# Audio tower block on one core: the loads of k's stacks are begun by ScalarE instead of SyncE

## The chip, the cores and the metric

One Trainium2 chip, one core in use. The metric is the device time of one execution in microseconds (us), lower is better. One execution handles all 64 batch items.

## What is computed

For each of 64 items, x holds 750 rows of 64 features: three parts of 250 rows (origin, emap, lbp). The reference, cut to what matters:

```python
x_origin, x_emap, x_lbp = jnp.split(x, 3, axis=1)
h = cross_attn(x_origin, x_emap) + cross_attn(x_origin, x_lbp)   # 8 heads of 8, layer norm first
n = _layernorm(h)
h = h + softmax_attention(n, one head of 64, rows masked where q or k begins with 0)
n = _layernorm(h)
e = argmax(n @ router_w.T + router_b)                           # 1 of 32 experts
h = h + relu(relu(n @ W1[e] + b1[e]) @ W2[e] + b2[e])
```

In `cross_attn` q comes from the origin part, k and v from the other part (a "side", of which there are two), all after the layer norm and a linear map; the result is `softmax(q k^T / 8) v` per head, mapped by Wo.

## The kernel before

**Stages.** An item goes through eight stages, N A B C D E F G, one per iteration of the program's loop: iteration t works on stage N of item t, stage A of item t-1, and so on to G of item t-7. So a full iteration does one item's worth of work, and the time of the kernel is nearly the number of iterations times the period of one. N is the first layer norm. A makes q and k of the 8 heads ("z", three bf16 parts of it) and v. B finds each score row's maximum (`max_pair`, TensorE into `max_bank`, reduced by VectorE). C computes the scores again with the maximum taken off, and their exponentials (`exp_pair`, TensorE into `exp_bank`, ScalarE to `probs`), and `pv` multiplies with v. D finishes the first attention, E is the second attention, F and G are the experts.

**Slots.** B and C have 16 units (2 sides by 8 heads), taken two at a time: the 8 slots of an iteration. TensorE does `exp_pair` and `max_pair` for units 0, 2, ... 14, with pieces of the other stages between them; ScalarE's order has the matching exponentials, and what the diff calls slots 10 and 12 are the places behind units 10 and 12. Each engine's order is written out by hand, and engines wait for one another by semaphores.

**The stacks.** q and k of an item reach the score matmuls through DRAM. In stage A ScalarE copies z's high part out of PSUM (L707), VectorE takes the rest (`z_rest`, L896), GpSimd splits it (`z_parts`, L1056 and L1059), and SyncE stores the three parts to `zd` (L327). When that store has landed, 12 loads fill `q_stack` and `k_stack` in SBUF, in three terms for each of two halves (`par`) of the partitions: 24, 16 and 8 rows. A load of q (L296) repeats 8 rows of one part 3, 2 or 1 times; a load of k (L299) takes 24, 16 or 8 rows of both sides. All 12 raise one semaphore, `stacks_loaded`, and TensorE's first `max_pair` of the next iteration waits for all of them.

**The shifts.** The maxima found in B go to the same stacks as three more rows of q: GpSimd splits them, TensorE turns them, ScalarE copies them (`shift_take`, L685, raising `shT_taken`), SyncE stores them to `shift_parts` (L279) and, when that has landed, loads them into `q_stack` (L286). Side 0's maxima are ready in the middle of stage B's own iteration; side 1's in the next one. The first `exp_pair` of C waits for side 0's load (`shift_loaded`).

**SyncE's order.** All DMAs are begun by SyncE, whose queue holds, in an iteration: shift store and load of side 1, the two stores of z, the load of the next x, the store of y, then a wait for the stores of z, the loads of terms 0 and 1, shift store of side 0, the loads of term 2, and shift load of side 0:

```python
wait(sp, parts_stored, a * (16 * PARTS_DMAS) + 16 * PARTS_DMAS)
for term in range(2):
    load_terms(term, (k - 1) % BUFS)
...
shift_store(0, b)
...
load_terms(2, (k - 1) % BUFS)
...
shift_load(0, b, (k - 2) % BUFS)
```

The stacks have three buffers, for the stages A (being loaded), B and C (being read).

Of the kernel before, what the change touches and what calls it, by code (L numbers as in the profile page):

```python
# [18 lines left out]
SIDES = 2  # L19
UNITS = SIDES * HEADS  # L20
SLOTS = UNITS // 2
PAIRS = HEADS // 2
# [10 lines left out]
BUFS = 3  # L33
# [17 lines left out]
def audio_tower_kernel(nc, x, w65, ln_gb, w1aug, w2, b2, qk2_w, o2_w, bo2, ident, expert_rank, shift_rows, out):  # L51
    with ExitStack() as ctx:
        def sb(name, shape, dt=F32):
            return ctx.enter_context(nc.sbuf_tensor(name, shape, dt))
# [7 lines left out]
        def sem(name):  # L62
            return ctx.enter_context(nc.semaphore(name))
# [5 lines left out]
        zd = nc.dram_tensor("zd", (1 + SIDES, 3, D, NT), BF16, kind="Internal").ap()  # L69
# [5 lines left out]
        m = ctx.enter_context(nc.psum_tensor("m", [128, 3, 512], F32))  # L75
# [51 lines left out]
        k_stack = [sb(f"k_stack{i}", [128, SIDES, PAIRS, NT], BF16) for i in range(BUFS)]  # L127
# [57 lines left out]
        parts_stored = sem("parts_stored")  # L185
        stacks_loaded = sem("stacks_loaded")
# [43 lines left out]
        PARTS_DMAS, STACK_DMAS, SHIFT_LOADS = R, 12, 2  # L230

        def wait(eng, semaphore, value):
            if isinstance(value, int) and value <= 0:
                return
            eng.wait_ge(semaphore, value)
# [7 lines left out]
        def batches(t, live):  # L243
            return [t - i for i in range(DEPTH)], lambda s: s in live
# [13 lines left out]
        def weight(name):  # L258
            lo, hi = COLS[name]
            return w_sb[:, lo:hi]  # L260

        def has_next(n):
            return not (isinstance(n, int) and n + 1 == BATCH)

# [2 lines left out]
        @block.sync  # L267
        def _(sp):
            xs = x.rearrange("n (s p r) d -> n p s r d", s=3, r=R)
            ys = out.rearrange("n (p r) d -> n p r d", r=R)  # L270
            q_terms = zd[0].rearrange("a (i m g) c -> m a i (g c)", m=2, g=PAIRS)
            k_terms = zd[1:1 + SIDES].rearrange("s a (i m g) c -> m (a i) s (g c)", m=2, g=PAIRS)


            TERMS = ((0, 24, 0), (24, 16, 1), (40, 8, 2))

            def shift_store(side, batch):
                wait(sp, shT_taken[side], batch + 1)
                sp.dma_start(shift_parts[side].rearrange("m a g (r c) -> r (m a g) c", r=R),  # L279
                             sh_rows[:, side, :]).then_inc(shift_stored[side], 16)  # L280

            def shift_load(side, batch, k):
                wait(sp, shift_stored[side], batch * 16 + 16)
                for par in range(2):
                    row = 64 * par + SHIFT + 3 * side
                    sp.dma_start(q_stack[k][row:row + 3], shift_parts[side, par]).then_inc(shift_loaded[side], 16)  # L286

            def load_x(n):
                sp.dma_start(x_in[:].rearrange("p (s r) d -> p s r d", r=R),
                             xs[n] if isinstance(n, int) else xs[bass.ds(n, 1)].squeeze(0)).then_inc(x_loaded, 16)  # L290

            def load_terms(term, k):
                first, rows, part = TERMS[term]
                for par in range(2):
                    at = 64 * par + first
                    sp.dma_start(q_stack[k][at:at + rows].rearrange("p g c -> p (g c)"),  # L296
                                 q_terms[par, part].unsqueeze(0).to_broadcast([rows // DH, DH, PAIRS * NT])
                                 ).then_inc(stacks_loaded, 16)
                    sp.dma_start(k_stack[k][at:at + rows].rearrange("p s g c -> p s (g c)"),  # L299
                                 k_terms[par, 0:rows]).then_inc(stacks_loaded, 16)  # L300

            load_x(0)
            lo, hi = COLS["o1"]
            for dst, src in ((id32[:], ident), (w_sb[:], w65), (gb_sb[:], ln_gb),
                             (qk2_w_sb[:], qk2_w.rearrange("c (i j) -> c i j", i=2)), (o2_w_sb[:], o2_w),
                             (wo2[0:D, 0:D], w65[0:D, lo:hi]), (wo2[D:, 0:D], w65[0:D, lo:hi]),
                             (ob_raw[:], w65[D:D + 1, lo:hi].to_broadcast([P, D]))):
                sp.dma_start(dst, src).then_inc(first_loaded, 16)
            for dst, src in ((b2_raw[0:2 * EXPERTS], b2[0:2 * EXPERTS]), (b2_raw[2 * EXPERTS:], b2[0:2 * EXPERTS]),
                             (w1_raw[:], w1aug[0:D + 1]), (expand[0:EXPERTS], w1aug[128 - EXPERTS:]),  # L310
                             (expand[D:D + EXPERTS], w1aug[128 - EXPERTS:]),
                             (w2_sb[:], w2.rearrange("(c p) d -> p c d", p=128)), (bo2_raw[:], bo2.to_broadcast([P, D])),
                             (rank_sb[:], expert_rank.to_broadcast([P, EXPERTS]))):
                sp.dma_start(dst, src).then_inc(consts_loaded, 16)
            for i in range(BUFS):
                for par in range(2):
                    sp.dma_start(k_stack[i][64 * par + SHIFT:64 * par + KROWS], shift_rows).then_inc(consts_loaded, 16)

            def iteration(t, k, live):
                (n, a, b, c, d, e, f, g), on = batches(t, live)  # L320
                if on("C"):
                    shift_store(1, c)
                    shift_load(1, c, (k - 3) % BUFS)
                if on("A"):
                    wait(sp, z_low, a + 1)
                    for r in range(R):
                        sp.dma_start(zd[:, :, :, r * P:(r + 1) * P].rearrange("s a d c -> d (s a) c"),  # L327
                                     z_parts[D * r:D * r + D].rearrange("p s a c -> p (s a) c")).then_inc(parts_stored, 16)
                if on("N") and has_next(n):
                    wait(sp, ln1["centered"], n + 1)  # L330
                    load_x(n + 1)
                if on("G"):
                    wait(sp, y_ready, g + 1)
                    sp.dma_start(ys[g] if isinstance(g, int) else ys[bass.ds(g, 1)].squeeze(0), y_sb[:]).then_inc(y_stored, 16)
                if on("A"):
# [3 lines that stand above are left out]
                if on("B"):  # L339
                    shift_store(0, b)  # L340
                if on("A"):
                    load_terms(2, (k - 1) % BUFS)
                if on("B"):
                    shift_load(0, b, (k - 2) % BUFS)

            run(iteration, sp.Fori)
            sp.wait_ge(y_stored, 16 * BATCH)
# [305 lines left out]
        def _(act):  # L653
            act.wait_ge(first_loaded, 16 * N_FIRST_DMAS)
            act.wait_ge(first_set, N_FIRST_SET)
            act.wait_ge(a2_ready, 1)
            act.activation(a2_sb[:], m2[:, 0:2 * D], ACT.Copy, scale=SCALE).then_inc(w_taken, 1)
            act.wait_ge(vT_ready, 1)
# [8 lines left out]
            for r in range(R):  # L667
                rows = slice(D * r, D * r + D)
# [18 lines left out]
            def expert_relu(i, f, src):  # L687
                wait(act, hid_ready[i], f + 1)
                wait(act, outT_ready, f)
                act.activation(hidden[:, :, 2 * i:2 * i + 2, :].rearrange("p r h c -> p r (h c)"), src,  # L690
                               ACT.Relu).then_inc(relu_done[i], 1)

            def iteration(t, k, live):
# [67 lines left out]
                if on("F"):  # L761
                    wait(act, ohT_ready, f + 1)
                    wait(act, outT_ready, f)
                    act.copy(one_hotT[:], m0[:, 0:P]).then_inc(ohT_taken, 1)

                if on("C"):
                    exp_pair(12, c)
                if on("F"):
                    expert_relu(0, f, m[:, 0:2, 0:2 * P])
                    expert_relu(1, f, m[:, 1:3, 0:2 * P])  # L770

                if on("C"):
                    exp_pair(14, c)
# [9 lines left out]
                if on("F"):  # L783
                    wait(act, outT_ready, f + 1)
                    wait(act, out_ready, f)
                    act.copy(outT[:], m0[:, 0:P]).then_inc(outT_taken, 1)

            run(iteration, act.Fori)

        @block.vector  # L790
        def _(dve):
# [82 lines left out]
            def iteration(t, k, live):  # L874
# [107 lines left out]
                if on("N") and has_next(n):  # L982
                    dve.wait_ge(x_loaded, n * 16 + 32)
                    norm_sum(ln1, x_in[:], st1, n + 1)
# [152 lines left out]
```

## Time and profile before

| | |
|---|---|
| median of 3 runs | 1477.17 us (1473.07 to 1486.38) |
| the profiled execution's own time | 1483.12 us |
| its span, first to last instruction | 1481.3 us |
| so outside the span | 1.8 us |
| TensorE busy in the span | 1297.6 us (88%) |
| ScalarE busy | 896.7 us (61%) |
| VectorE, GpSimd busy | 945.7 us (64%), 803.3 us (54%) |
| mean granted clock of TensorE | 0.914 of 2.4 GHz |

The busy share is an average over the span; a TensorE that is 88% busy can still wait in every iteration for the same thing. "SPq" is SyncE's queue: an "SPq" row is the time that the issue of a DMA took on SyncE, and a "DMA" row the time from an issue until the data had landed.

### The profile page before, as it was taken

Reading aid. Unit: us, or ns where it says so; the run is one execution under the profiler, and the core shown is the slowest. Engines: PE = TensorE matmul, PEld = TensorE weight load, DVE = VectorE, ACT = ScalarE, POOL = GpSimd, SP = SyncE. Lnnn points to the kernel's source line nnn. Section 1 sums busy time; section 2 is a strip of 40 time slices with the busy share of each in tenths; the row PEclk is TensorE's granted clock in tenths of the full one; section 3 lists DMA queues with packets and bytes.
Section 4 is the critical chain, followed back from the end, with each engine's and each line's share of the span. In section 5 each row is a group of like instructions: output and inputs, shape, how many; then the busy total and the mean of one; then the engine's idle time right before and its main releaser. Section 6 shows DMA issues by size and latency. Waiting matters only on the chain.

```text
span 1481.3 us, 41555 instructions
## 1 busy us (share of the span) xinstructions
PE 1297.6 (88%) x14235; PEld 875.5 (59%) x14235; DVE 945.7 (64%) x1973; ACT 896.7 (61%) x1677; POOL 803.3 (54%) x1860
## 2 busy tenths in 40 slices
PE   3679899988988999899888999988998899999976
PEld 1235566666666666666566666666666666666654
DVE  3446667666766676667666766776676676666621
ACT  1145666666666666666666666666666666666651
POOL 2234656556656556555656555655565565656331
PEclk9788999999999899999999989999998998999985
DMA  2122222222222222222222222222222222222100
GB/s 52 44 59 49 50 61 60 48 50 62 58 50 51 62 54 50 54 62 50 53 55 63 54 49 55 63 52 51 55 62 44 52 62 55 50 55 59 32 5 6
DMA packets 143107, 76.23 MB, mean 51 GB/s; under 512 B 91444, under 2 KB 142901, under 8 KB 143066
## 3 DMA queue, kind: packets, MB, share of 16 engines
q1 hardware_dynamic: 143066, 75.70, 21.9%
q8 instruction: 24, 0.39, 0.1%
q14 instruction: 17, 0.14, 0.0%
HBM read 51.60 MB, written 24.06 MB: 51 GB/s over the span
## 4 chain that ended last, share of the span: by engine, by line
DMA 38%; SPq 24%; PE 18%; issue 8%; POOL 7%; DVE 3%; ACT 1%; POOLq 0%; ACTq 0%; DVEq 0%
DMA zd<-z_parts 19%; DMA shift_parts<-sh_rows 12%; SPq L296 12%; SPq L299 7%; DMA q_stack<-shift_parts 6%; PE exp_bank L392 4%; POOL z_parts L1059 4%; POOL z_parts L1056 3%; PE max_bank L377 3%; SPq L327 3%; PE m L455 3%; DVE z_rest L896 2%; PE m L454 2%; SPq L286 1%; PE o_bank L406 1%
## 5 line engine op out<-in xcount | busy, mean ns | idle before, releaser
L870 DVE TENSOR_REDUCE neg_max<-max_bank 125x4 f32<-125x1000 f32 x512 | 613.8, 1199 | 381.1 <-PE max_bank L377 377.4
L679 ACT ACTIVATE probs<-exp_bank 125x1000 f32<-125x1000 f32 x512 | 514.6, 1005 | 174.5 <-PE exp_bank L392 162.1
L392 PE MATMUL exp_bank<-q_stack,k_stack 51*125 51x250 bf16 (+1 forms) x2048 | 228.5, 304 | 122.1 <-DMA q_stack<-shift_parts 120.7
L406 PE MATMUL o_bank<-probs,v_aug 125*32 125x250 f32 x4096 | 295.6, 410 | 0.0
L377 PE MATMUL max_bank<-k_stack,q_stack 48*125 48x250 bf16 x2048 | 215.4, 290 | 9.0 <-DMA k_stack<-zd 6.9
L392 PEld LDWEIGHTS exp_bank<-q_stack,k_stack 51*125 51x125 bf16 (+1 forms) x2048 | 112.9, 142 | 173.2 <-DMA q_stack<-shift_parts 91.9
L1021 POOL TENSOR_TENSOR st<-st,minus_half 125x2 f32<-125x2 f32 (+1 forms) x192 | 175.3, 913 | 15.0
L406 PEld LDWEIGHTS o_bank<-probs,v_aug 125*32 125x32 f32 x4096 | 113.2, 116 | 96.1 <-issue 52.8
L1018 POOL TENSOR_TENSOR st<-st,eps_sum 125x2 f32<-125x2 f32 (+1 forms) x192 | 38.3, 200 | 215.0 <-DVE st L863 215.0
L377 PEld LDWEIGHTS max_bank<-k_stack,q_stack 48*125 48x125 bf16 x2048 | 127.7, 144 | 27.4 <-DVE neg_max L870 8.6
L690 ACT ACTIVATE hidden<-m 128x500 f32<-128x500 f32 x128 | 75.3, 588 | 80.1 <-PE m L428 80.1
L735 ACT ACTIVATE p<-m,neg_max 125x250 f32<-125x250 f32 x128 | 53.1, 466 | 105.3 <-DVE neg_max L929 105.3
L998 POOL TENSOR_TENSOR sq<-xc 125x128 f32<-125x128 f32 (+1 forms) x192 | 104.2, 543 | 15.0
L1025 POOL TENSOR_TENSOR xn<-xc,st 125x126 f32<-125x126 f32 (+1 forms) x192 | 103.5, 539 | 15.1
L1076 POOL TENSOR_TENSOR h1b<-h,bo_sb 125x130 f32<-125x130 f32 x64 | 29.6, 463 | 145.5 <-DVE h L951 145.5
L428 PE MATMUL m<-x3P,w_sb 64*128 64x125 f32 x1024 | 101.8, 305 | 0.0
L1056 POOL TENSOR_TENSOR z_parts<-z_rest,one 128x375 bf16<-128x375 f32 x64 | 52.0, 812 | 81.6 <-DVE z_rest L896 81.6
L1035 POOL TENSOR_TENSOR sh_parts<-neg_max,one 125x16 bf16<-125x16 f32 x128 | 27.4, 214 | 108.4 <-DVE neg_max L870 108.2
L428 PEld LDWEIGHTS m<-x3P,w_sb 64*128 64x128 f32 x1024 | 80.6, 195 | 2.1
L413 PE MATMUL m<-id,xn 125*128 125x125 f32 x320 | 65.9, 294 | 14.9 <-POOL xn L1025 12.8
L863 DVE TENSOR_REDUCE st<-sq 125x2 f32<-125x128 f32 (+1 forms) x192 | 70.7, 368 | 4.3 <-POOL sq L998 4.3
L630 PE MATMUL m<-hidden,w_sb 128*64 128x125 f32 x1024 | 71.7, 283 | 1.4 <-ACT hidden L690 1.4
(138 smaller groups left out, 2139.6 us busy)
## 6 DMA issues: line engine op xcount, KB each, us to landing
zd<-z_parts SPq DMA_DIRECT2D x128, 140.6 KB, 4.2
x_in<-x SPq DMA_DIRECT2D x64, 187.5 KB
k_stack<-zd SPq DMA_DIRECT2D x128, 93.8 KB
k_stack<-zd SPq DMA_DIRECT2D x128, 62.5 KB
q_stack<-zd SPq DMA_DIRECT2D x128, 46.9 KB
q_stack<-shift_parts SPq DMA_DIRECT2D x256, 5.9 KB
q_stack<-zd SPq DMA_DIRECT2D x128, 31.2 KB
k_stack<-zd SPq DMA_DIRECT2D x128, 31.2 KB
```

What stands on the lines that cost most here:

```text
L296: sp.dma_start(q_stack[k][at:at + rows].rearrange("p g c -> p (g c)"), q_terms[par, part].unsqueeze(0).to_broadcast([rows // DH, DH, PAIRS ...
L299: sp.dma_start(k_stack[k][at:at + rows].rearrange("p s g c -> p s (g c)"), k_terms[par, 0:rows]).then_inc(stacks_loaded, 16)
L377: last = pe.matmul(max_bank[0:P, par, r * NT:(r + 1) * NT], q_stack[k][at:at + SHIFT, pair, r * P:(r + 1) * P], k_stack[k][at:at + SHIFT, ...
L392: last = pe.matmul(exp_bank[0:P, par, kt * NT:(kt + 1) * NT], k_stack[k][at:at + rows, side, pair, kt * P:(kt + 1) * P], q_stack[k][at:at ...
L406: last = pe.matmul(o_bank[32 * j:32 * j + 32, side * NT:(side + 1) * NT], v_aug[k][:, side * R + kt, head, :], probs[:, head, kt, :], star ...
L428: last = pe.matmul(m[:, banks[r], at], w1_sb[D * r:D * r + D, units], x3P[D * r:D * r + D, :], start=False, stop=True, skip_group_check=True)
L679: act.activation(probs[:, head:head + 2].rearrange("p h k q -> p h (k q)"), exp_bank[0:P, :, 0:R * NT], ACT.Exp, scale=SCALE).then_inc(exp ...
L870: dve.tensor_reduce(neg_max[:, side].rearrange("p r (m g) -> p m r g", g=PAIRS)[:, :, :, pair], max_bank[0:P, :, 0:R * NT].rearrange("p m ...
L998: pool.tensor_tensor(sq[:], xc[:], xc[:], ALU.mult).then_inc(ln["squared"], 1)
L1021: pool.tensor_tensor(st[:, 4], st[:, 3], minus_half[:].to_broadcast([P, groups]), ALU.pow).then_inc(ln["rstd"], 1)
L1025: pool.tensor_tensor(xn[:, :, 0:D - 1], xc[:, :, 0:D - 1], st[:, 4].unsqueeze(2).to_broadcast([P, groups, D - 1]), ALU.mult).then_inc(ln[" ...
L1056: pool.tensor_tensor(z_parts[:, :, 1, :], z_rest[:], one[:].unsqueeze(2).to_broadcast([128, 1 + SIDES, P]), ALU.mult).then_inc(z_mid, 1)
```

## The change

SyncE's six loads of k per item go to ScalarE. `load_k(par, k)` issues the three loads of one half: behind unit 10's exponentials and the copy of `one_hotT` for half 0 (after a wait for the stores of z), and behind the two Relu of the expert hidden layer for half 1. SyncE keeps the six loads of q. The semaphore, its count, the data and the buffers are the same.

```diff
-            k_terms = zd[1:1 + SIDES].rearrange("s a (i m g) c -> m (a i) s (g c)", m=2, g=PAIRS)
...
-                    sp.dma_start(k_stack[k][at:at + rows].rearrange("p s g c -> p s (g c)"),
-                                 k_terms[par, 0:rows]).then_inc(stacks_loaded, 16)
...
+            k_terms = zd[1:1 + SIDES].rearrange("s a (i m g) c -> m (a i) s (g c)", m=2, g=PAIRS)
+
+            def load_k(par, k):
+                for first, rows, _ in TERMS:
+                    at = 64 * par + first
+                    act.dma_start(k_stack[k][at:at + rows].rearrange("p s g c -> p s (g c)"),
+                                  k_terms[par, 0:rows]).then_inc(stacks_loaded, 16)
...
                     act.copy(one_hotT[:], m0[:, 0:P]).then_inc(ohT_taken, 1)
+                if on("A"):
+                    wait(act, parts_stored, a * (16 * PARTS_DMAS) + 16 * PARTS_DMAS)
+                    load_k(0, (k - 1) % BUFS)
 
                 if on("C"):
                     exp_pair(12, c)
                 if on("F"):
                     expert_relu(0, f, m[:, 0:2, 0:2 * P])
                     expert_relu(1, f, m[:, 1:3, 0:2 * P])
+                if on("A"):
+                    load_k(1, (k - 1) % BUFS)
 
                 if on("C"):
                     exp_pair(14, c)
```

SyncE's queue in a full iteration, from the first load of the stacks to side 0's shift load, in the kernel before (L296 and L299 are the loads of q and k, L279 the shift store, L286 the shift load):

```order
L296 DMA q_stack<-zd 24x1x1000
L299 DMA k_stack<-zd 24x2x1000
L296 DMA q_stack<-zd 24x1x1000
L299 DMA k_stack<-zd 24x2x1000
L296 DMA q_stack<-zd 16x1x1000
L299 DMA k_stack<-zd 16x2x1000
L296 DMA q_stack<-zd 16x1x1000
L299 DMA k_stack<-zd 16x2x1000
L279 DMA shift_parts<-sh_rows 2x24x125
```

The same stretch in the changed kernel, with the term 2 loads of q and the shift load behind it (L295 is now the load of q, L278 the shift store, L285 the shift load):

```order
L295 DMA q_stack<-zd 24x1x1000 x2
L295 DMA q_stack<-zd 16x1x1000 x2
L278 DMA shift_parts<-sh_rows 2x24x125
L295 DMA q_stack<-zd 8x1000 x2
...
L285 DMA q_stack<-shift_parts 3x1000 x2
```

Four loads stand ahead of the shift store instead of eight.

ScalarE from the copy of `one_hotT` to the last exponential of an iteration, before (L679 is the exponential, L690 the Relu of the experts):

```order
L764 CAST one_hotT<-m 128x125
L679 ACTIVATE probs<-exp_bank 125x1000
L690 ACTIVATE hidden<-m 128x2x250 x2
L679 ACTIVATE probs<-exp_bank 125x1000
L777 ACTIVATE x2P<-m 128x125
```

And in the changed kernel (L684 and L695 are the exponential and the Relu, L658 the loads of k):

```order
L769 CAST one_hotT<-m 128x125
...
L658 DMA k_stack<-zd 24x2x1000
L658 DMA k_stack<-zd 16x2x1000
L658 DMA k_stack<-zd 8x2x1000
L684 ACTIVATE probs<-exp_bank 125x1000
L695 ACTIVATE hidden<-m 128x2x250 x2
L658 DMA k_stack<-zd 24x2x1000
L658 DMA k_stack<-zd 16x2x1000
L658 DMA k_stack<-zd 8x2x1000
L684 ACTIVATE probs<-exp_bank 125x1000
```

Three loads now stand ahead of the exponential of unit 12, and three ahead of that of unit 14.

## Rows read from the trace of the kernel before

**Rows 1.** The page: TensorE's busy time, and the last chain by engine.

```profile
PE 1297.6 (88%) x14235; PEld 875.5 (59%) x14235; DVE 945.7 (64%) x1973; ACT 896.7 (61%) x1677; POOL 803.3 (54%) x1860
...
DMA 38%; SPq 24%; PE 18%; issue 8%; POOL 7%; DVE 3%; ACT 1%; POOLq 0%; ACTq 0%; DVEq 0%
```

**Rows 2.** The chain in order of time, 742 to 752 us (start, length, what).

```profile
742.34 0.76 SPq L296
...
743.15 0.44 SPq L299
...
743.63 0.73 SPq L296
...
744.40 0.45 SPq L299
...
744.90 0.64 SPq L296
...
745.58 0.41 SPq L299
...
746.03 0.63 SPq L296
...
746.71 0.41 SPq L299
...
747.16 2.94 DMA shift_parts<-sh_rows
...
750.12 0.24 SPq L286
...
750.40 1.43 DMA q_stack<-shift_parts
```

**Rows 3.** Timeline of TensorE, 731 to 753 us (start, length, instruction, [idle before <-releaser]).

```profile
731.38 0.43 PE L392 MATMUL exp_bank<-q_stack,k_stack 51*125 51x250 bf16 x4 [2.31 <-DMA q_stack<-shift_parts]
...
746.57 0.23 PE L425 MATMUL m<-one_hotT,mask_w 64*128 64x125 bf16 x2
...
749.44 0.28 PE L633 MATMUL m<-one_hotT,b_parts 128*128 128x125 bf16 x2
751.87 0.43 PE L392 MATMUL exp_bank<-q_stack,k_stack 51*125 51x250 bf16 x4 [2.15 <-DMA q_stack<-shift_parts]
752.13 0.38 PE L377 MATMUL max_bank<-k_stack,q_stack 48*125 48x250 bf16 x4
```

**Rows 4.** Timeline of ScalarE in the same iteration.

```profile
742.81 0.26 ACT L685 CAST sh_rows<-m 48x125 bf16<-48x125 f32 x1 [0.15 <-PE m L416]
...
744.38 0.27 ACT L764 CAST one_hotT<-m 128x125 bf16<-128x125 f32 x1 [0.28 <-PE m L587]
744.74 1.00 ACT L679 ACTIVATE probs<-exp_bank 125x1000 f32<-125x1000 f32 x1
745.71 0.59 ACT L690 ACTIVATE hidden<-m 128x500 f32<-128x500 f32 x1
747.46 0.59 ACT L690 ACTIVATE hidden<-m 128x500 f32<-128x500 f32 x1 [1.16 <-PE m L428]
```

**Rows 5.** The L781 copy on ScalarE, once an iteration, 106 to 1367 us.

```profile
L781 ACT ACTIVATE x1P<-m x60: 489/502/503, 106.4 to 1366.7; 128x375 f32<-128x375 f32 x60
```

**Rows 6.** Two iterations by windows (us; busy by engine; PEclk; DMA share; GB/s).

```profile
769.40:791.70 22.30, 19.82 (x225) 13.39 (x223) 14.54 (x31) 14.01 (x28) 12.58 (x29) 0.92 0.24 57
791.70:811.40 19.70, 18.17 (x225) 12.69 (x223) 14.57 (x31) 13.84 (x28) 12.49 (x29) 1.00 0.23 54
```

**Rows 7.** Timeline of TensorE at the start of those two iterations.

```profile
772.61 0.43 PE L392 MATMUL exp_bank<-q_stack,k_stack 51*125 51x250 bf16 x4 [2.48 <-DMA q_stack<-shift_parts]
...
793.78 0.43 PE L392 MATMUL exp_bank<-q_stack,k_stack 51*125 51x250 bf16 x4 [1.33 <-DMA q_stack<-shift_parts]
```

**Rows 8.** The first item's last load of k: SyncE's timeline, then the chain.

```profile
40.15 0.30 SPq L299 DMA_DIRECT2D k_stack<-zd  x1
...
40.15 2.09 DMA k_stack<-zd
```

More of the change, by code:

```diff
@@ L260, in weight @@
             return w_sb[:, lo:hi]
+        TERMS = ((0, 24, 0), (24, 16, 1), (40, 8, 2))
         def has_next(n):
@@ L271, in _ @@
             q_terms = zd[0].rearrange("a (i m g) c -> m a i (g c)", m=2, g=PAIRS)
-            k_terms = zd[1:1 + SIDES].rearrange("s a (i m g) c -> m (a i) s (g c)", m=2, g=PAIRS)
-            TERMS = ((0, 24, 0), (24, 16, 1), (40, 8, 2))
             def shift_store(side, batch):
```

## The prediction

> **What bounds the kernel now.** I read the page first. TensorE is the busiest engine with 88%, but the chain that ended last is only 18% TensorE; 38% of it is DMA and 24% SyncE's queue [rows 1]. So the bound is a round trip through DRAM, not an engine. The chain in order of time shows which one, and it repeats in every iteration [rows 2]: the store of z lands at 742.3, SyncE issues eight loads of the stacks one behind the other, then the shift store of side 0 (2.94 us to landing), then the shift load (0.24 us issue and 1.43 us to landing), and only then does TensorE start the iteration's first `exp_pair`. TensorE's timeline shows the other end [rows 3]: its last matmul of the iteration ends at 749.72 and it stands still for 2.15 us. From 731.38 to 751.87 that round takes 20.49 us.
>
> The mean period is longer. The copy of x1P happens once an iteration, and 59 periods lie between its 60 instances from 106.4 to 1366.7 [rows 5]: 21.36 us. The difference is the clock. In the windows of two neighbouring iterations [rows 6] one took 22.3 us at a mean granted clock of 0.92, the next 19.7 us at 1.00 throughout; TensorE was busy for 19.82 and 18.17 us with the same matmuls, so part of the first ran at 1.2 instead of 2.4 GHz. The first began behind a wait of 2.48 us, the second behind one of 1.33 us [rows 7]. I take it that the long wait at the boundary brings the lower clock, and that a short one doesn't.
>
> **What the change takes off the chain.** Four issues of k stand ahead of the shift store: 0.44, 0.45, 0.41 and 0.41 us, 1.71 together, and 0.04 us behind each: 1.88 us [rows 2]. The four issues of q stay. The shift store then begins at 745.28 instead of 747.16. Nothing else holds it there: what it stores is ready when ScalarE's copy ends at 743.07 [rows 4]. The term 2 loads of q lie under the 2.94 us of the store, as before. So the shift rows would allow `exp_pair` at 749.99, a round of 18.61 us. TensorE's own last matmul ends at 749.72: that wait is all but gone, and something else is late next.
>
> The Trainium skill ("DMA: Bandwidth & Descriptors", section "Issuing engines are not separate DMA queues") says that beginning DMAs on several engines saves only the sequencer's time for the issue, usually small beside the DMA. By that rule little would be won; by the rows the issue is a fifth to a quarter of this chain, and the rows decide.
>
> **What it adds to ScalarE.** No row has an issue on ScalarE. I take SyncE's: 0.44, 0.41 and 0.30 us for 24, 16 and 8 rows [rows 2, 8], with 0.04 behind each 1.27 us for a half. I take ScalarE's queue to go on to the issue when the instruction ahead has begun, since its instructions begin before the one ahead has ended (the Relu at 745.71 in the exponential that ends at 745.74 [rows 4]). The other end, that it first lets that instruction finish, costs 0.27 us more at the first place and 0.59 us at the second.
>
> *Half 0, ahead of unit 12.* The store of z had landed at 742.3, so the new wait costs nothing. The copy of one_hotT begins at 744.38; the exponential starts at 745.65 instead of 744.74, 0.91 us later, and the first Relu behind it at 746.62 instead of 745.71; it ends at 747.21. TensorE's second expert group waits for that Relu and began at 746.57: TensorE waits until 747.26, 0.69 us. All that follows on TensorE moves by that: its last matmul to 750.41.
>
> *Half 1, ahead of unit 14.* The second Relu begins 0.89 us behind that group, as before (746.57 to 747.46), at 748.15. The three issues end at 749.42. Queued behind them is the exponential of unit 14, now 749.44 to 750.44, for which the next iteration's `exp_pair` waits: 750.48. Behind it stand the copies of x2P, x1P and outT, needed only after the first `max_pair`.
>
> *The new last step.* `max_pair` waits for all 12 loads. The only row with a landing of k's load is the first item's: 2.09 us, of which 0.30 is the issue, so 1.79 us after it [rows 8]. 749.42 and 1.79 make 751.21, and with 0.04 to start, 751.25. Before, `max_pair` stood at 752.13. So the period is 20.49 - 0.88 = 19.61 us, set by a new round: `max_pair`, TensorE's iteration, second Relu, issues, landing, `max_pair`.
>
> **The clock.** TensorE would wait 0.69 us inside the iteration, some 0.1 us ahead of `exp_pair` and about 0.5 us ahead of `max_pair`, each below the 1.33 us that left the clock at 2.4 GHz [rows 7]. So I drop the clock's loss.
>
> **The sum.** 59 x (21.36 - 19.61) = 103 us. From the profiled execution's 1483.1 us (span 1481.3 and 1.8 outside) that leaves 1380 us. The median of the runs shown is 6 us below the profiled time, much of a spread that comes and goes with the clock; I take nothing off for it. The first and last iterations I count at nothing: the fillers of the first ones and the tail without stage A are untouched.
>
> **Ends of the unknown costs.** A landing as short as the shift load's 1.43 us [rows 2] would leave the round over the exponential of unit 14 as the longest (731.38 to 750.48, 19.1 us): 59 x 2.26 = 133, 1350 us. Below that, TensorE's 18.2 us of matmuls [rows 6] and its waits leave little. If ScalarE's queue doesn't run ahead, the period is 19.61 + 0.27 + 0.59 = 20.47 us: 59 x 0.89 = 53, 1430 us. I stay at the value in between because the rows of ScalarE show instructions that overlap.
>
> **Rivals.**
>
> *The two queues hinder each other (slower).* ScalarE's first three issues fall from 744.4, where SyncE has its third and fourth load of q and the shift store (0.64, 0.63, 0.63 us). If only one can be served at a time and they take turns, ScalarE stands behind part of the third and the whole of the other two, some 1.4 us on top of 1.27. Then the exponential of unit 12 starts at about 747.0, the first Relu ends at 748.6, and TensorE waits 2.1 us for it instead of 0.69. The period becomes 19.61 + 1.4 = 21.0 us, and with a wait of 2.1 us the clock falls again as often as now (21.36 - 20.49 = 0.87 us an iteration): 21.9 us, 59 x 0.5 = 30, 1513 us. It decides once turns cost ScalarE more than about 1.2 us and the clock falls too. Against it: the shift load's issue takes 0.24 us, so an issue isn't bound to be long; for it: with one queue in use no row can show a second one waiting.
>
> The Trainium skill ("Perfetto Trace Analysis", section "DMA Instruction — HWDGE (DVE, Sync)") says that the block that makes descriptors is shared by two sequencers and locked while one uses it, the waiting for the lock counting in the issue's duration. By that rule this rival would hold; no run here shows it yet.
>
> *ScalarE's queue waits for the engine, or its issues are dearer.* The period is 20.5 us, without the clock's loss 1430 us; at 0.7 us an issue instead of 0.42, 0.8 us more per half, both halves on the round: 21.2 us, 1474 us: no change.
>
> *The clock goes on falling.* The waits shrink as computed, but three short ones cost as much clock as one long one: 19.61 + 0.87 = 20.48 us, 1431 us.
>
> *TensorE bound.* Landing and issue hide entirely: 19.1 us or less, 1350 us and below.
>
> **How the numbers follow.** Forecast (about 1360 to 1420) 0.52; TensorE bound 0.08; clock goes on 0.09; dearer issues on ScalarE 0.14, of it a third within 1% of now; queues that hinder each other 0.17, of it 0.13 slower and 0.04 near no change. About 1% is what a measurement of this kernel can tell from no change. Faster 0.52 + 0.08 + 0.09 + 0.09 = 0.78, same 0.09, slower 0.13. The range runs from 1345, where only part of the TensorE bound case is left out, to 1465, which takes in the middle of the dearer issues and leaves out the slower case.
>
> **What would show it right or wrong.** Right: TensorE's wait ahead of `exp_pair` falls from 2.15 us to under 0.5; a wait of `max_pair` for the loads of k appears; the second expert group waits about 0.7 us for the first Relu; the granted clock rises from 0.914 to 0.97 or more; the shift store follows four issues of q. Wrong: issues on ScalarE well over 0.45 us, or SyncE's issues longer than now (the queues hinder each other); a granted clock that stays near 0.91 with short waits; a period over 20.5 us.

## The result, and the profile after

The changed kernel takes 1438.76 us (median of 10 runs, 1434.51 to 1450.1) where the kernel before took 1477.75 beside it: a ratio of 0.974 (0.971 to 0.977). The direction and the range of the forecast hold; the gain is 39 us, and 103 us were forecast. The signs that the prediction named do not all hold: TensorE's wait ahead of `exp_pair` did not fall under 0.5 us, no wait for the loads of k appeared, the clock stayed below 0.97, and the period is over 20.5 us. In the profiled execution TensorE's granted clock rose from 0.914 to 0.961, and the period of an iteration, again from the 60 copies of x1P, fell from 21.36 to (1325.8 - 104.6) / 59 = 20.70 us:

```profile
L791 ACT ACTIVATE x1P<-m x60: 481/489/490, 104.6 to 1325.8; 128x375 f32<-128x375 f32 x60
```

On the page SyncE's share of the last chain fell from 24% to 16% [rows 1], as it should; the DMAs' share rose from 38% to 47%:

```profile
PE 1240.3 (86%) x14235; PEld 842.7 (59%) x14235; DVE 943.4 (66%) x1973; ACT 887.6 (62%) x1677; POOL 801.2 (56%) x1860
...
DMA 47%; SPq 16%; PE 16%; issue 8%; POOL 8%; DVE 3%; ACT 1%; POOLq 0%; ACTq 0%; DVEq 0%
```

The chain in order of time shows where it went (start, length, what; L295 is q's load, L285 the shift load):

```profile
760.12 0.76 SPq L295
...
760.92 0.72 SPq L295
...
761.69 0.63 SPq L295
...
762.36 0.61 SPq L295
...
763.01 4.03 DMA shift_parts<-sh_rows
...
767.06 0.23 SPq L285
...
767.33 1.67 DMA q_stack<-shift_parts
```

The store begins 2.89 us behind the landing of z, against 4.82 in [rows 2]: the four issues are gone. But the same store of 11.7 KB now needs 4.03 us to land where it needed 2.94, and the load behind it 1.67 instead of 1.43. Over the stores of 56 iterations in the trace (landing of the semaphore less the begin of the issue) the mean went from 2.94 to 4.18 us. Over the chain's rows of the shift load it went from 1.46 to 1.85. So of 1.93 us saved 1.24 and some 0.4 came back.

The packets in the trace show which part of the landing grew. The store moves 48 packets of 250 bytes. The first of them begins 1.89 us behind the issue in the kernel before and 3.02 us behind it in the changed kernel (means of the same 56 iterations); from then to the end of the last packet it is 0.48 and 0.55 us. So the store itself is hardly slower: it begins late. In the iteration above its first packet begins at 765.95, and in the us before that the 16 DMA engines are busy for a share of 0.18, which is about three of them (last two figures: DMA share, GB/s):

```profile
764.95:765.95 1.00, 1.00 (x21) 0.82 (x17) 0.00 (x0) 0.33 (x1) 0.56 (x2) 1.00 0.18 60
```

So it does not wait because all 16 are busy.

TensorE and ScalarE in the same iteration (start, length, instruction, [idle before <-releaser]; ACTq is the issue of a DMA on ScalarE):

```profile
764.73 0.23 PE L422 MATMUL m<-one_hotT,mask_w 64*128 64x125 bf16 x2 [0.62 <-ACT hidden L695]
...
767.59 0.28 PE L630 MATMUL m<-one_hotT,b_parts 128*128 128x125 bf16 x2
769.13 0.43 PE L389 MATMUL exp_bank<-q_stack,k_stack 51*125 51x250 bf16 x4 [1.26 <-DMA q_stack<-shift_parts]
769.41 0.43 PE L374 MATMUL max_bank<-k_stack,q_stack 48*125 48x250 bf16 x4
```

```profile
761.85 0.27 ACT L769 CAST one_hotT<-m 128x125 bf16<-128x125 f32 x1 [0.28 <-PE m L584]
761.93 1.16 ACTq L658 DMA_DIRECT2D k_stack<-zd  x3
763.19 1.00 ACT L684 ACTIVATE probs<-exp_bank 125x1000 f32<-125x1000 f32 x1 [1.08 <-issue]
764.10 0.58 ACT L695 ACTIVATE hidden<-m 128x500 f32<-128x500 f32 x1
765.62 0.59 ACT L695 ACTIVATE hidden<-m 128x500 f32<-128x500 f32 x1 [0.94 <-PE m L425]
765.62 1.10 ACTq L658 DMA_DIRECT2D k_stack<-zd  x3
```

TensorE waits at two places: 0.62 us for the first Relu (0.69 forecast), and still 1.26 us for the shift rows (2.15 before, [rows 3]). The issues on ScalarE begin 0.08 and 0.00 us after the instruction ahead has begun. The waits of TensorE over the whole run (us in total, times, longest):

```profile
PE exp_bank L389 <- DMA q_stack<-shift_parts: 85.7, 62, 4.4
PE m L422 <- ACT hidden L695: 49.4, 62, 1.2
...
PE max_bank L374 <- DMA k_stack<-zd: 0.4, 1, 0.4
```

`max_pair`, the forecast's new last step, hardly ever waits for the loads of k.

So two questions: what makes the store begin late, and where the 39 us come from, when this one round won only 20.49 - 20.20 = 0.29 us (748.93 to 769.13 against 731.38 to 751.87)? For the second, the trace's clock gives a hint: before, 34 of these 60 iterations had a stretch at 1.2 GHz, 184 us in all; after, 9 of them, 44 us. The whole round, cut into its steps, shows where that enters (means of 56 full iterations, us):

| step of the round | before | changed |
|---|---|---|
| first `exp_pair` to the issue of z's first store | 6.54 | 6.06 |
| z's stores, to landing | 5.16 | 5.23 |
| landing of z to the issue of the shift store | 4.85 | 2.92 |
| shift store, to landing | 2.95 | 4.18 |
| shift load and start of `exp_pair` | 1.84 | 2.20 |
| sum | 21.33 | 20.59 |

The first step holds TensorE's matmuls for z and the work on them by ScalarE, VectorE and GpSimd. In iterations without a stretch at 1.2 GHz it takes 5.94 us before and 5.96 in the changed kernel, so what it lost from 6.54 to 6.06 goes with the clock: 0.48 of 0.74 us. The other four steps, those through DRAM, won 0.26.

### The profile page after: what moved, and what is told of

It reads as the page before. It is cut to its first block, busy times and chain, and to the rows that moved or that the text cites. A ratio compares the mean times of both kernels' runs of the same rounds, so it can differ in the third digit from the quotient of the medians.

```text
span 1437.9 us, 41609 instructions
## 1 busy us (share of the span) xinstructions
PE 1240.3 (86%) x14235; PEld 842.7 (59%) x14235; DVE 943.4 (66%) x1973; ACT 887.6 (62%) x1677; POOL 801.2 (56%) x1860
## 4 chain that ended last, share of the span: by engine, by line
DMA 47%; SPq 16%; PE 16%; issue 8%; POOL 8%; DVE 3%; ACT 1%; POOLq 0%; ACTq 0%; DVEq 0%
DMA zd<-z_parts 20%; DMA shift_parts<-sh_rows 18%; SPq L295 12%; DMA q_stack<-shift_parts 8%; PE exp_bank L389 4%; POOL z_parts L1069 4%; POOL z_parts L1066 4%; SPq L324 3%; PE max_bank L374 3%; DVE z_rest L906 2%; PE m L452 2%; PE m L451 2%; SPq L285 1%; PE m L413 1%; PE o_bank L403 1%
## 5 line engine op out<-in xcount | busy, mean ns | idle before, releaser
L684 ACT ACTIVATE probs<-exp_bank 125x1000 f32<-125x1000 f32 x512 | 515.2, 1006 | 214.2 <-PE exp_bank L389 110.1
L389 PE MATMUL exp_bank<-q_stack,k_stack 51*125 51x250 bf16 (+1 forms) x2048 | 217.2, 291 | 87.1 <-DMA q_stack<-shift_parts 85.7
L403 PE MATMUL o_bank<-probs,v_aug 125*32 125x250 f32 x4096 | 275.8, 387 | 0.0
L374 PE MATMUL max_bank<-k_stack,q_stack 48*125 48x250 bf16 x2048 | 204.9, 278 | 7.7 <-DMA q_stack<-zd 5.6
L389 PEld LDWEIGHTS exp_bank<-q_stack,k_stack 51*125 51x125 bf16 (+1 forms) x2048 | 106.7, 134 | 136.7 <-DMA q_stack<-shift_parts 68.2
L403 PEld LDWEIGHTS o_bank<-probs,v_aug 125*32 125x32 f32 x4096 | 108.8, 111 | 85.1 <-issue 37.7
L374 PEld LDWEIGHTS max_bank<-k_stack,q_stack 48*125 48x125 bf16 x2048 | 118.1, 136 | 25.8 <-DVE neg_max L880 6.6
L695 ACT ACTIVATE hidden<-m 128x500 f32<-128x500 f32 x128 | 74.9, 585 | 67.0 <-PE m L425 67.0
L422 PE MATMUL m<-one_hotT,mask_w 64*128 64x125 bf16 x512 | 57.7, 222 | 50.5 <-ACT hidden L695 49.4
```

What stands on the lines that cost most here:

```text
L374: last = pe.matmul(max_bank[0:P, par, r * NT:(r + 1) * NT], q_stack[k][at:at + SHIFT, pair, r * P:(r + 1) * P], k_stack[k][at:at + SHIFT, ...
L389: last = pe.matmul(exp_bank[0:P, par, kt * NT:(kt + 1) * NT], k_stack[k][at:at + rows, side, pair, kt * P:(kt + 1) * P], q_stack[k][at:at ...
L403: last = pe.matmul(o_bank[32 * j:32 * j + 32, side * NT:(side + 1) * NT], v_aug[k][:, side * R + kt, head, :], probs[:, head, kt, :], star ...
L684: act.activation(probs[:, head:head + 2].rearrange("p h k q -> p h (k q)"), exp_bank[0:P, :, 0:R * NT], ACT.Exp, scale=SCALE).then_inc(exp ...
```

## The experiments

The runs came in three groups of four, each beside its own runs of the kernel before, whose median was 1459, 1515 and 1475 us. Times of different groups are therefore compared by their ratios, and with care: the kernel before loses a different amount to the clock each time, and in all four traces of the second group z's stores took 5.5 us to land, where they took 5.1 to 5.2 in all other traces. Only runs of one group are compared closely.

### First group: the store, and the clock

**e1_k_late.** All loads of k behind the second Relu.

```diff
-                if on("A"):
-                    wait(act, parts_stored, a * (16 * PARTS_DMAS) + 16 * PARTS_DMAS)
-                    load_k(0, (k - 1) % BUFS)
...
                     expert_relu(1, f, m[:, 1:3, 0:2 * P])
                 if on("A"):
+                    wait(act, parts_stored, a * (16 * PARTS_DMAS) + 16 * PARTS_DMAS)
+                    load_k(0, (k - 1) % BUFS)
                     load_k(1, (k - 1) % BUFS)
```

> The changed kernel with all six loads of k behind the second Relu, so that none is issued before the shift store has landed. In the changed kernel the shift store takes 4.21 us to landing (mean of 60 in the chain) where it took 2.95 before. Theory X (the store is held up by ScalarE's three loads of k that are in flight beside it): the store comes back to about 3.0 us, the shift load stays slow or gets slower, since all six loads of k now lie beside it. Theory Q (the store is held up by SyncE's own four loads of q, which now stand ahead of it without loads of k between them): the store stays at 3.9 to 4.2 us. TensorE's wait for the first Relu (0.65 to 1.05 us) goes under both; the exponential of unit 14 comes some 1.1 us later. Time 1415 to 1445 us by X, 1430 to 1455 us by Q.

Measured: 1504 us (1479 to 1512), ratio 1.031 (1.023 to 1.038), slower than before and outside both forecasts; even the fastest of its four runs, which is the profiled one, is above every run of the kernel before beside it (1454 to 1471). The store's mean is 3.29 us: neither theory alone. It lost 0.89 of the 1.24 us; 0.35 stayed. The edit does not keep the loads of k wholly out of the store's time: in 44 of 56 iterations the first of them is issued before the store has landed, though on average behind its first packet (2.57 against 2.33 us from the store's issue). The rest of the time went elsewhere, as the waits of TensorE show:

```profile
PE exp_bank L389 <- DMA q_stack<-shift_parts: 101.5, 46, 4.6
PE exp_bank L389 <- ACT probs L684: 21.2, 18, 1.3
PE max_bank L374 <- DMA k_stack<-zd: 15.2, 30, 1.0
```

The exponential of unit 14 and the loads of k are now late as well, and the shift load, with six loads of k beside it, takes 2.84 us from its issue where it took 2.11 in the changed kernel. 24 of 60 iterations of this run had a lower clock.

**e2_q_split.** Each load of q in pieces of 8 rows.

```diff
-                    sp.dma_start(q_stack[k][at:at + rows].rearrange("p g c -> p (g c)"),
-                                 q_terms[par, part].unsqueeze(0).to_broadcast([rows // DH, DH, PAIRS * NT])
-                                 ).then_inc(stacks_loaded, 16)
+                    for row in range(at, at + rows, DH):
+                        sp.dma_start(q_stack[k][row:row + DH].rearrange("p g c -> p (g c)"),
+                                     q_terms[par, part]).then_inc(stacks_loaded, 16)
```

(and `STACK_DMAS` 18 instead of 12)

> The changed kernel with each load of q cut into pieces of 8 rows (12 loads instead of 6, the same bytes), loads of k as in the changed kernel. Theory Q (the four wide loads of q, that repeat 8 rows 3 or 2 times, pile up in few places ahead of the store): the store lands in about 3.0 us again, the first exp_pair comes 1 us or more earlier, about 1400 to 1420 us. Theory X (ScalarE's loads of k beside it): the store stays at 3.9 us or more, and the time within 15 us of the changed kernel's 1438. If ten issues of 8 rows cost SyncE more than four wide ones (2.9 us), the store begins later by what they cost more.

Measured: 1380 us, ratio 0.944 (0.938 to 0.949), the fastest of its group. Ten pieces ahead of the store cost SyncE 3.32 us where four wide loads cost 2.85, and yet the store comes home earlier, with the loads of k where the change put them (L296 is the piece of q):

```profile
712.33 0.29 SPq L296
...
712.66 2.64 DMA shift_parts<-sh_rows
...
715.60 2.32 DMA q_stack<-shift_parts
```

The store's mean is 2.45 us, less than in the kernel before, and its first packet begins 1.34 us behind its issue instead of 3.02. So the wide loads of q carry the larger part: theory Q, with X on top of it when both are in flight. Only the shift load got slower (2.61 us from its issue).

The Trainium skill ("DMA: Bandwidth & Descriptors", section "Why a DMA increments its semaphore by 16 and not by 1") says that a DMA runs on the largest number of engines, at most 16, that divides the slowest dimension (other than one of size 1) of both its sides. By that rule a load of 24 rows made of 3 repeats runs on 3 engines, one of 16 rows on 2, the shift store on 2, and a piece of 8 rows on 8. The shorter landings agree with it, and so does the trace's record of semaphore steps: the shift store raises its semaphore in 3 steps, and the loads of the stacks raise theirs in 108 steps an item before and 184 in e2. With one step for each engine of that rule and one more for each DMA on fewer than 16, the six loads of q make 32 and the twelve pieces 108, which is the recorded difference of 76. On which engines a DMA ran no run here shows.

**e3_store_early.** The store behind the first load of q.

```diff
-                    for term in range(2):
-                        load_terms(term, (k - 1) % BUFS)
+                    load_terms(0, (k - 1) % BUFS, (0,))
                 if on("B"):
                     shift_store(0, b)
                 if on("A"):
-                    load_terms(2, (k - 1) % BUFS)
+                    load_terms(0, (k - 1) % BUFS, (1,))
+                    for term in (1, 2):
+                        load_terms(term, (k - 1) % BUFS)
```

(and the last argument of `load_terms` now names the halves to load)

> The changed kernel with side 0's shift store moved ahead: behind the first load of q instead of the fourth. The store then begins some 2.1 us earlier, if what it stores is ready (ScalarE's copy ended 0.75 us behind the landing of z in the kernel before). Theories X and Q both: less stands ahead of it, it lands in about 3 us, and the first exp_pair no longer waits for the shift rows; what is late next is the exponential of unit 14 or the loads of k. Period 19.1 to 19.6 us instead of 20.7: 1340 to 1385 us. If the store takes over 5 us because all loads of q now pass beside it: no faster than 1420.

Measured: 1398 us, ratio 0.956 (0.950 to 0.962), short of 1385. The store's mean is 2.60 us, but the shift load, now behind the other loads of q, takes 3.49 us from its issue. What is late next is what the prediction had named:

```profile
PE m L423 <- ACT hidden L696: 56.2, 62, 1.5
PE exp_bank L390 <- DMA q_stack<-shift_parts: 18.8, 20, 3.4
PE max_bank L375 <- DMA k_stack<-zd: 17.5, 46, 0.9
```

**e4_before_fill.** The kernel before, with six matmuls that compute nothing that is used in TensorE's boundary wait.

```diff
+                if on("N") and on("G"):
+                    wait(pe, x2P_taken, d + 1)
+                    for _ in range(6):
+                        pe.matmul(m2, id16[:], id16[:].unsqueeze(1).to_broadcast([128, 4, 128]), start=True, stop=True)
```

> The kernel before with six matmuls of the identity on TensorE (results never read) at the end of each full iteration, where it stands still for 2.15 us. They compute nothing that is used, and take some 1.6 us of that wait. Theory C (the wait at the boundary lets the clock fall, and that is worth 0.87 us an iteration): the granted clock rises to 0.96 or more, the period falls from 21.36 to about 20.5 us, 1425 to 1440 us. Rival (the clock follows something else, or its loss is hidden): the clock stays near 0.91 and the time at 1470 to 1485 us.

Measured: 1439 us at a clock of 0.970, ratio 0.984 (0.978 to 0.990). The six matmuls stand in the wait and shorten it:

```profile
706.40 1.46 PE L640 MATMUL m<-id 128*128 128x512 bf16 x6
708.90 0.43 PE L392 MATMUL exp_bank<-q_stack,k_stack 51*125 51x250 bf16 x4 [1.05 <-DMA q_stack<-shift_parts]
```

Iterations with a lower clock fell to 3 of 60, from 34 in the trace of the kernel before. The round through DRAM is as it was (store 2.89 us), and yet 20 us are won: the price of the long wait is the clock behind it. Theory C holds; its size was not 0.87 us an iteration here but 20 / 59 = 0.34, beside a kernel before that ran at about 0.933 in this group and not at 0.914.

### Second group: is the wait for the Relu what ate the gain?

**e5_again.** The changed kernel as it is.

> The changed kernel as it is, timed beside the three runs that follow and a further set of runs of the kernel before. The ratio of the first comparison was 0.974. The shift store should take about 4.2 us to landing again and TensorE wait for the first Relu in nearly every iteration. If the kernel before runs at about 1459 us here, as it did beside the last four runs, and the changed kernel at 1438, the ratio is 0.985: what the change is worth then depends on how much the clock costs the kernel before.

Measured: 1451 us where the kernel before took 1515: ratio 0.958 (0.952 to 0.965). The store's mean is 4.18 us again. The runs of the kernel before beside it had clocks of 0.901 to 0.918 (0.925 to 0.945 in the first group): what the change is worth differs with what the clock costs the kernel before.

**e6_k_between.** Half 0's loads of k between the two Relus.

```diff
-                if on("A"):
-                    wait(act, parts_stored, a * (16 * PARTS_DMAS) + 16 * PARTS_DMAS)
-                    load_k(0, (k - 1) % BUFS)
...
                     expert_relu(0, f, m[:, 0:2, 0:2 * P])
+                if on("A"):
+                    wait(act, parts_stored, a * (16 * PARTS_DMAS) + 16 * PARTS_DMAS)
+                    load_k(0, (k - 1) % BUFS)
+                if on("F"):
                     expert_relu(1, f, m[:, 1:3, 0:2 * P])
```

> The changed kernel with half 0's loads of k between the two Relus instead of ahead of unit 12. ScalarE waits there 0.94 us for TensorE, and the three issues take about 1.1. TensorE's wait for the first Relu (0.80 us on average) goes to nothing. Theory: the shift rows bound the period, so the wait inside the iteration was paid out of the wait at the boundary, and taking it away only lengthens the other one: within 10 us of the changed kernel, unless the shift store gains from the loads of k coming later (3.3 us where it has none beside it). Rival: the wait for the Relu is what ate the forecast gain: 0.8 us x 59 = 47 us less, 1390 us.

Measured: 1497 us, ratio 0.989 (0.983 to 0.995). The wait for the Relu is gone, and the kernel is 45 us slower than the changed kernel beside it. The rival falls, and the theory named a size that was too small: the wait did not merely move, it met the clock. In the waits of TensorE all of it stands at the boundary now, and some way behind a wait of 1.76 us the same matmuls take longer (0.67 and 1.89 us where the changed kernel has 0.43 and 1.05; the granted clock from 634.7 to 637.7 is 0.51):

```profile
PE exp_bank L389 <- DMA q_stack<-shift_parts: 131.4, 60, 5.5
```

```profile
633.04 0.43 PE L389 MATMUL exp_bank<-q_stack,k_stack 51*125 51x250 bf16 x4 [1.76 <-DMA q_stack<-shift_parts]
...
634.74 0.67 PE L389 MATMUL exp_bank<-q_stack,k_stack 51*125 51x250 bf16 x4
...
635.75 1.89 PE L403 MATMUL o_bank<-probs,v_aug 125*32 125x250 f32 x16
```

37 of 60 iterations had a lower clock (198 us), against 12 (58 us) in e5_again; the granted clock is 0.911 against 0.957. The store's mean is 4.18 us in both. By the steps of the round an iteration became 0.80 us longer: 0.58 of it lies from the first `exp_pair` to the issue of z's store, where the slower matmuls are, and 0.24 in the shift load, which takes 2.22 us from its issue instead of 1.98. So most of the loss is the clock's, and not all of it.

**e7_split_between.** e2's pieces of q with e6's place for the loads of k.

> Loads of q in pieces of 8 rows (as in the run with 12 loads of q, 1380 us) and half 0's loads of k between the Relus. The store stays at about 2.5 us or falls to 2.2 with k later. If the shift rows still bound the period, the time stays at 1375 to 1385; if the Relu wait (0.57 us there) now counts, because the wait ahead of exp_pair was only 0.68 us, the period falls by up to 0.5 us: 1350 to 1365.

Measured: 1427 us, outside both forecasts, ratio 0.945 (0.939 to 0.951). The ratio equals e2's, but the kernel before was slower here, so that says little. The wait for the Relu is gone here too, and 17 of 60 iterations had a lower clock where e2 had 2. Of the 0.69 us by which an iteration is longer than e2's, 0.35 lie in the step with TensorE's matmuls for z and 0.39 in z's stores, which are slower in this whole group.

**e8_split_between_early.** The same with the store behind three pieces of q, by the edit of e3.

> The same with side 0's shift store begun behind the first three pieces of q instead of ten. The store begins up to 2.3 us earlier if its rows are ready, the shift load then stands behind the other nine pieces of q. The first exp_pair no longer waits for the shift rows; max_pair waits for the last loads of k or exp_pair for the exponential of unit 14. Period 18.9 to 19.4 us: 1325 to 1360 us. If all loads land later because more is in flight at once, no faster than 1375.

Measured: 1443 us, ratio 0.953 (0.947 to 0.960): a miss. The store lands in 2.14 us, but the shift load is issued behind the other nine pieces and takes 3.40 us from its issue; 25 of 60 iterations had a lower clock.

### Third group: the round without the clock

**e9_before_fill.** e4's kernel again.

> The kernel before with the six unused matmuls in the boundary wait, again, so that it stands beside the next run. Theory C: clock 0.96 or more whatever the kernel before itself takes here (1459 to 1515 us so far), about 1439 us.

Measured: 1452 us at 0.966, ratio 0.983 (0.975 to 0.990); 13 us more than expected, with the same ratio as e4.

**e10_after_fill.** The changed kernel with three such matmuls at the same place.

> The changed kernel with three unused matmuls in its shorter boundary wait (about 0.8 of 1.15 us). With the clock kept up in both, the difference to the run before it is what the change does to the round through DRAM alone. By the chain rows of the two profiled runs the issues saved are 1.88 us, the store gives back 1.24 and the shift load 0.36: 0.3 us an iteration, 17 us: 1415 to 1430 us beside 1439. Rival (the Relu wait costs time as well, or the forecast gain of 0.88 us is there once the clock is kept): 1390 us or below; or no gain at all, 1435 to 1440.

Measured: 1431 us at 0.971, ratio 0.969 (0.962 to 0.976). With the clock kept up in both, the change is worth 1452 - 1431 = 21 us, near the 17 that the rows of store and load give, far from 52 (0.88 us in 59 iterations). So the round's part of the gain is shown apart from the clock's. The boundary wait is down to this, the wait for the Relu unchanged:

```profile
PE m L422 <- ACT hidden L699: 51.3, 62, 1.3
PE exp_bank L389 <- DMA q_stack<-shift_parts: 35.3, 47, 5.1
```

**e11_split_again.** e2's kernel again.

> The changed kernel with loads of q in pieces of 8 rows, again, on the chip of these runs: clock about 0.97, 1378 to 1390 us, since its waits of about 0.6 us at two places leave the clock up.

Measured: 1382 us at 0.975, ratio 0.937 (0.930 to 0.944); the store's mean 2.40 us.

**e12_split_between_fill.** e7's kernel with four such matmuls at the boundary.

> The pieces of 8 rows, half 0's loads of k between the two Relus, and four unused matmuls in the boundary wait, which was 1.7 us there with 17 of 60 iterations at a lower clock. Theory: with the clock kept up the period is the 19.7 to 19.9 us that its undisturbed iterations had: 1380 to 1395 us, no better than the run before it, since the shift rows bound both. Rival (the Relu wait counts): 1360 us or less.

Measured: 1385 us at 0.972, ratio 0.938 (0.931 to 0.946), no different from e11 and as the theory said: where the shift rows set the period and the clock is up, the wait for the Relu is free. The two rounds are not the same in their parts: the store's mean is 2.76 us here and 2.40 in e11, and the shift load takes 2.31 from its issue against 2.64.

## Why the prediction was right and wrong

**Right: the issues leave the chain.** The store begins 2.89 us behind the landing of z; 2.94 were forecast.

**Right: ScalarE.** Three issues took 1.16 and 1.10 us in the iteration shown, 1.36 and 1.11 on average (forecast 1.27), one 0.37 us in the median, and ScalarE's queue does go on while the instruction ahead runs. TensorE waits 49.4 / 62 = 0.80 us for the first Relu on average; 0.69 was forecast.

**Wrong: "exp_pair at 749.99, a round of 18.61 us".** This is the step that failed. I carried the store's 2.94 us and the load's 1.43 over from the kernel before, although I had moved what travels beside and ahead of them. They took 4.18 and 1.85 us on average in the changed kernel, and 1.13 of the 1.24 us that the store took longer passed before its first packet. The round came out at 20.20 us instead of 18.61, and it still sets the period.

What the runs showed in its place: the four wide loads of q now follow one another in 2.9 instead of 4.8 us, and the loads of k enter from a second queue at the same time. Putting the loads of k behind the second Relu gave back 0.89 us (e1); cutting the wide loads of q gave back 1.73 us with the loads of k still there (e2). Both count, the wide loads more. The two amounts are not additive. That the store waits before its first packet is shown by the packets. That it waits behind the wide loads of q, which are on few engines, is argued from e2 and from the share of busy engines; behind which transfers it waits is not shown. e6 is a warning: there the first loads of k are issued 0.6 us behind the store and it still takes 4.18 us, so it is not enough to issue them behind it. The next x's load and y's store (packets of 512 bytes) are a rival that no run moved: their last packet ends 1.8 us behind the landing of z in the kernel before, in the changed one and in e2. As e2's store lands in 2.45 us beside them, they do not hold it up by themselves; what they add is not tested.

**Wrong, as a consequence: "max_pair waits for the loads of k".** The forecast's round of 19.61 us over issues and landing was never the longest; that wait came to 0.4 us in the whole run. It does appear when the shift rows come earlier (17.5 us in e3) or the loads of k later (15.2 us in e1).

**Right in kind, too large: the clock.** The forecast dropped 0.87 us an iteration for it, because TensorE's wait would fall into short ones. The wait did fall into two, but the one at the boundary stayed at 1.1 to 1.3 us and 9 of 60 iterations kept a lower clock. The term was too large from the start: it compared the mean with one round of 20.49 us, while the 21 iterations of the kernel before without a stretch at 1.2 GHz take 20.75, which leaves some 0.6. By the steps of the round 0.48 came back. e6 shows on what it hangs: with the wait for the Relu gone and the store as slow as ever, the lower clock came back, and with it most of 45 us.

**The sum.** Forecast 1.75 us an iteration, 0.88 from the round and 0.87 from the clock; measured 0.66 over the 59 periods, and over the 56 full iterations 0.74, of it 0.26 from the steps through DRAM and 0.48 from the clock. The part of the round through DRAM is 15 us by these steps, 17 by the two chains (0.29 x 59) and 21 by e9 against e10; the rest of the 39 us is the clock's. That 1438.76 us lies inside the range owes something to its width: the range was made to hold rivals that did not come.

**The rivals.** *Two queues that hinder each other* was the right thought in the wrong place. Issues on ScalarE that meet SyncE's are stretched: the second of a half, 0.37 us in the mean where SyncE issues nothing beside it, takes 0.50 where it does. The shortest and median stand beside a longest of 1122 ns,

```profile
L658 ACTq DMA_DIRECT2D k_stack<-zd x384: 270/372/1122, 34.7 to 1346.2; - x192
```

and in one such iteration the second and third took 0.63 and 0.59 us. But that cost the Relu wait about a tenth of a us on average (0.80 against 0.69), not 1.4, and SyncE's issues did not get longer (0.76, 0.72, 0.63, 0.61 us above, 0.76, 0.73, 0.64, 0.63 in [rows 2]); the hindrance that counted lay in the transfers. The stretched issues agree in kind with the block that makes descriptors, shared by two sequencers, which the Trainium skill describes ("Perfetto Trace Analysis", section "DMA Instruction — HWDGE (DVE, Sync)"), with a price that is small here. *Dearer issues*: no. *The clock goes on falling*: not in most iterations, but in 9 of 60. *TensorE bound*: never reached; e11 comes nearest, at a period of 19.7 us.

## What to carry to other kernels

Taking issues off a queue lets what follows start earlier, but it also packs the same transfers into less time. Here a store's time to landing hung on what was issued around it, so when you move the neighbours of a transfer, bound it anew, and look first at whether loads that repeat few rows can be cut into smaller pieces. A wait on TensorE cost more than its length here where the clock fell behind it (e4, e6); before removing a short wait elsewhere, ask into which long one its time will flow. The version that beat both kernels (1380 and 1382 us, ratios 0.944 and 0.937) has the change and the cut loads of q; no run has the cut loads of q with the loads of k left on SyncE, so how much of its gain needs the change is not shown.

## What the runs showed of the hardware that was not expected

- A store of 11.7 KB landed in 2.1 to 4.2 us on average (e8, changed kernel), with the same bytes and other loads around it; most of the difference passed before its first packet (1.28 and 3.02 us from the issue).
- Cutting 6 loads into 12 with the same bytes cost 0.47 us of issue ahead of the store and made its time to landing 1.73 us shorter (e2).
- Removing a wait of 0.8 us inside each iteration made the kernel 45 us slower (e6): it joined the wait at the boundary, and a stretch at the lower clock came in 37 of 60 iterations instead of 12. Some three quarters of the loss lie in the step that holds TensorE's matmuls, the rest in the shift load.
- The same kernel before had medians of 1459, 1475, 1478 and 1515 us in four sets of runs. With the cut loads of q it was 1380 and 1382 us in two of them. A clock that stays up does not alone make a kernel steady: e4's kernel took 1439 and 1452 us in the same two, at 0.970 and 0.966.
